# A decoder layer on eight cores: order of the first head group, load pieces of the first two weight units, and the last norm and store

### What is the reference?

```python
# block 1: decayed linear attention, 32 heads of 128, one set of four heads is a "group"
qkv = silu(x @ qkv_w.T);  gate = sigmoid(x @ gate_w.T)
attn = ((q @ k.T) * decay) @ v           # blockwise in the reference, whole here
x = layernorm(x + (gate * norm_w * rmsnorm(attn)) @ out_w.T)
# block 2: cross attention to ctx, 32 heads, 8 key/value heads, rope, mask, softmax
x = layernorm(x + softmax(rope(x @ Wq) @ rope(ctx @ Wk).T / sqrt(128)) @ (ctx @ Wv) @ Wo)
# block 3: silu-gated feed-forward, 1376 wide, integer weights times a scale
x = layernorm(x + ((silu(x @ Wg.T * s) * (x @ Wu.T * s)) @ Wd.T) * s)
```

### Which lines change?

Four things are changed. In group 0 TensorE makes the scores before the gate's product (in the other groups after it, as before). Units 0 and 1 (the first q and k) are loaded in two pieces of 512 KB with rows of 4 KB, in place of four of 256 KB with rows of 2 KB. Both tables are laid out anew. The last norm is one operation on all 512 columns in place of two on 256, and the result is stored in two halves of 64 rows, one issued by SyncE and one by ScalarE, in place of two halves of 256 columns, both by SyncE.

```diff
-PIECES = {0: [slice(k, k + 1) for k in range(KC)], 1: [slice(k, k + 1) for k in range(KC)],
-          2: [slice(0, 2), slice(2, 4)], 3: [slice(0, 2), slice(2, 4)]}
+PIECES = {n: [slice(0, 2), slice(2, 4)] for n in range(4)}
+ROW_HALVES = [slice(0, P // 2), slice(P // 2, P)]
...
-HI_AHEAD = {("v", 0): 8, ("gate", 0): 11, ("q", 1): 13, ("y_hi", 0): 15, ("k", 1): 16, ("v", 1): 17,
+HI_AHEAD = {("k", 0): 8, ("turned_q", 0): 10, ("v", 0): 14, ("gate", 0): 15, ("y_hi", 0): 17, ("turned_q", 1): 18,
+            ("v", 1): 24, ("gate", 1): 25, ("q", 2): 28, ("y_hi", 1): 30, ("k", 2): 31, ("turned_q", 2): 32,
...
-LO_AHEAD = {("k_t", 0): 8, ("probs", 0): 9, ("z", 0): 11, ("norm_w", 0): 12, ("y_lo", 0): 16, ("probs", 1): 19,
+LO_AHEAD = {("k_t", 0): 9, ("probs", 0): 11, ("z", 0): 13, ("y", 0): 15, ("y_lo", 0): 16, ("k_t", 1): 19,
...
-            for c, cols in enumerate(COLUMN_HALVES):
-                sp.wait_ge(normed, 3 + c)
-                sp.dma_start(out[:, cols], x_res[:, cols]).then_inc(stored, 16)
+            sp.wait_ge(normed, 3)
+            sp.dma_start(out[ROW_HALVES[0], :], x_res[ROW_HALVES[0], :]).then_inc(stored, 16)
             sp.wait_ge(stored, 32)
...
             mid_hi_of(F_PARTS - 1)
+            act.wait_ge(normed, 3)
+            act.dma_start(out[ROW_HALVES[1], :], x_res[ROW_HALVES[1], :]).then_inc(stored, 16)
...
-            for cols in COLUMN_HALVES:
-                nc.vector.tensor_scalar(x_res[:, cols], x_res[:, cols], mean_var[:, 0:1], inv[3][:, :],
-                                        ALU.subtract, ALU.mult).then_inc(normed, 1)
+            nc.vector.tensor_scalar(x_res[:, :], x_res[:, :], mean_var[:, 0:1], inv[3][:, :], ALU.subtract, ALU.mult)\
+                .then_inc(normed, 1)
...
-                project(("gate", g), x_parts)
-                scores(g)
-                if g >= 1:
+                if g == 0:
+                    scores(g)
+                    project(("gate", g), x_parts)
+                else:
+                    project(("gate", g), x_parts)
+                    scores(g)
                     output(("out", g - 1))
                 times_v(g)
```

More of the change, by code:

```diff
@@ L151 @@
-LO_AHEAD = {("k_t", 0): 8, ("probs", 0): 9, ("z", 0): 11, ("norm_w", 0): 12, ("y_lo", 0): 16, ("probs", 1): 19,
[L152 to L158, removed]
+HI_AHEAD = {("k", 0): 8, ("turned_q", 0): 10, ("v", 0): 14, ("gate", 0): 15, ("y_hi", 0): 17, ("turned_q", 1): 18,
+            ("v", 1): 24, ("gate", 1): 25, ("q", 2): 28, ("y_hi", 1): 30, ("k", 2): 31, ("turned_q", 2): 32,
+            ("gate", 2): 33, ("square", 2): 35, ("q", 3): 36, ("y_hi", 2): 37, ("k", 3): 39, ("turned_q", 3): 42,
+            ("v", 3): 43, ("gate", 3): 45, ("square", 3): 47, ("k", 4): 48, ("gate", 4): 55, ("k", 5): 56,
+            ("turned_q", 5): 57, ("v", 5): 58, ("gate", 5): 63, ("square", 5): 65, ("q", 6): 66, ("k", 6): 67,
+            ("turned_q", 6): 68, ("v", 6): 74, ("square", 6): 75, ("q", 7): 76, ("y_hi", 6): 77,
+            ("turned_q", 7): 78, ("gate", 7): 83, ("square", 7): 84, ("load_exp", 0): 89, ("y_hi", 7): 91,
+            ("vx", 0): 92, ("x_full", 1): 95, ("exps", 0): 97, ("turned_probs", 0): 101, ("exps", 1): 102,
+            ("exps", 2): 106, ("turned_probs", 2): 108, ("turned_probs", 3): 109, ("exps", 4): 112,
+            ("yx_hi", 3): 113, ("turned_probs", 4): 114, ("exps", 5): 115, ("exps", 6): 121,
+            ("turned_probs", 6): 122, ("yx_hi", 6): 123, ("turned_probs", 7): 124, ("x_hi", 2): 127,
+            ("f_gate", 0): 129, ("f_gate", 1): 134, ("f_gate", 2): 135, ("mid_hi", 2): 138}
@@ new lines @@
+LO_AHEAD = {("k_t", 0): 9, ("probs", 0): 11, ("z", 0): 13, ("y", 0): 15, ("y_lo", 0): 16, ("k_t", 1): 19,
+            ("probs", 1): 20, ("z", 1): 23, ("y", 1): 25, ("y_lo", 1): 30, ("rows", 0): 31, ("z", 2): 33,
+            ("y", 2): 34, ("y_lo", 2): 37, ("k_t", 3): 38, ("probs", 3): 39, ("z", 3): 42, ("y", 3): 45,
+            ("y_lo", 3): 47, ("k_t", 4): 48, ("probs", 4): 50, ("z", 4): 52, ("y", 4): 53, ("y_lo", 4): 54,
+            ("k_t", 5): 58, ("probs", 5): 59, ("z", 5): 62, ("y", 5): 63, ("y_lo", 5): 64, ("k_t", 6): 68,
+            ("probs", 6): 69, ("z", 6): 71, ("y", 6): 72, ("y_lo", 6): 76, ("k_t", 7): 77, ("ctx_lo", 0): 79,
+            ("z", 7): 83, ("y", 7): 84, ("rotated_kx", 0): 86, ("rope_scale", 0): 89, ("x_lo", 1): 91,
+            ("qx", 1): 92, ("capped", 0): 95, ("normalise", 0): 97, ("normalise", 1): 101, ("normalise", 2): 105,
@@ L159 @@
             ("normalise", 3): 107, ("normalise", 4): 109, ("yx_lo", 3): 110, ("normalise", 5): 112,
-            ("yx_lo", 4): 113, ("normalise", 6): 114, ("capped", 7): 115, ("normalise", 7): 116, ("yx_lo", 6): 123,
-            ("side_outx", 0): 124, ("normed", 2): 127, ("mid", 1): 134, ("mid", 2): 135, ("mid_lo", 2): 137,
-            ("sum", 3): 138}
+            ("sined_qx", 7): 113, ("normalise", 6): 115, ("normalise", 7): 116, ("yx_lo", 6): 122,
+            ("side_outx", 0): 123, ("normed", 2): 125, ("mid", 0): 130, ("mid", 1): 132, ("mid", 2): 135,
@@ L165, in unit_shape @@
+            ("mid_lo", 2): 137, ("sum", 3): 138}
 def unit_shape(n):
```

### What did one profiled run look like?

One profiled execution on the slowest core, in us unless ns is written; L12 is line 12 of the kernel. 1 busy time (PEld: TensorE's weight loads), 2 busy tenths in 40 slices (PEclk: granted clock), 3 DMA queues, 4 the chain that ended last, 5 costly groups with the idle time before them and its releaser, 6 DMA issues.

```text
span 268.9 us, 3452 instructions; the slowest of 8 cores (264.5 to 268.9 us)
## 1 busy us (share of the span) xinstructions
PE 254.9 (95%) x1209; PEld 196.8 (73%) x1209; DVE 215.8 (80%) x284; ACT 188.6 (70%) x324; POOL 9.8 (4%) x16
## 2 busy tenths in 40 slices
PE   5797899999999999999999999989999999999992
PEld 3344788888888888888888766757777777568982
DVE  1104799798989889889989889899899977788974
ACT  1774789796777987768887756389585966866620
POOL 0000000001510000000000200000000000000000
PEclk9798899999999999999999999999999999999999
DMA  5999999999999999999999989978286876283001
GB/s 60 328 291 310 349 341 342 333 347 344 330 342 338 344 327 320 323 353 332 340 333 345 334 301 331 373 205 291 91 324 201 260 241 244 110 312 117 2 0 39
DMA packets 12577, 72.93 MB, mean 271 GB/s; under 512 B 1792, under 2 KB 2304, under 8 KB 4624
## 3 DMA queue, kind: packets, MB, share of 16 engines
q1 hardware_dynamic: 11952, 72.29, 80.4%
q10 hardware_dynamic: 576, 0.35, 0.6%
q0 software_dynamic: 32, 0.07, 0.1%
HBM read 72.44 MB, written 0.26 MB: 270 GB/s over the span
## 4 chain that ended last, share of the span: by engine, by line
PE 75%; issue 10%; DMA 5%; DVE 4%; SPq 3%; ACT 2%; POOLq 0%; POOL 0%; DVEq 0%
PE proj L1029 41%; PE acc L1029 16%; PE turned_ps L1118 7%; DMA raw<-weights 5%; PE scores_ps L1140 3%; PE y_ps L1152 3%; SPq L385 3%; PE scores_ps L1216 2%; PE y_ps L1231 2%; DVE w_lo L663 1%; PE y_ps L1081 1%; PE scores_ps L1081 1%; ACT pb L578 1%; DVE rotated L859 1%; DVE neg_max L902 0%
## 5 line engine op out<-in xcount | busy, mean ns | idle before, releaser
L663 DVE TENSOR_TENSOR w_lo<-raw,w_hi 128x1024 fp32r<-128x1024 f32 (+2 forms) x118 | 137.3, 1202 | 15.5 <-ACT w_hi L437 15.0
L437 ACT ACTIVATE w_hi<-raw 128x1024 fp32r<-128x1024 f32 (+2 forms) x118 | 117.7, 1040 | 7.9 <-DMA raw<-weights 7.6
L1029 PE MATMUL proj<-w_hi,x_hi 128*128 128x512 f32 (+1 forms) x168 | 71.5, 426 | 2.2 <-DVE w_lo L663 2.0
L1029 PE MATMUL proj<-w_lo,x_hi 128*128 128x512 f32 (+1 forms) x168 | 65.7, 391 | 0.0
L1029 PE MATMUL proj<-w_hi,x_lo 128*128 128x512 f32 (+1 forms) x168 | 51.9, 391 | 0.0
L1029 PEld LDWEIGHTS proj<-w_hi,x_hi 128*128 128x128 f32 x168 | 31.8, 189 | 9.0 <-issue 4.1
L1029 PEld LDWEIGHTS proj<-w_hi,x_lo 128*128 128x128 f32 x168 | 31.7, 189 | 7.0
L1029 PEld LDWEIGHTS proj<-w_lo,x_hi 128*128 128x128 f32 x168 | 32.0, 190 | 6.4 <-issue 1.4
L1029 PE MATMUL proj<-raw,x_raw 128*128 128x512 f32 x32 | 16.1, 655 | 3.2 <-DMA x_raw<-x_t 3.2
L578 ACT ACTIVATE pb<-pb,neg_max 128x128 f32<-128x128 f32 x32 | 12.4, 391 | 5.2 <-DVE neg_max L902 5.2
L1029 PEld LDWEIGHTS proj<-raw,x_raw 128*128 128x128 f32 x32 | 6.6, 211 | 11.3 <-issue 6.5
(11 more groups left out here) (153 smaller groups left out, 360.7 us busy)
## 6 DMA issues: line engine op xcount, KB each, us to landing
raw<-weights SPq DMA_DIRECT2D x56, 1024.0 KB, 13.4
raw<-ffn_weights SPq DMA_DIRECT2D x6, 1024.0 KB, 5.8
raw<-weights SPq DMA_DIRECT2D x8, 256.0 KB, 8.1
raw<-weights SPq DMA_DIRECT2D x4, 512.0 KB, 12.6
raw<-ffn_weights SPq DMA_DIRECT2D x2, 704.0 KB, 4.0
raw<-ffn_weights SPq DMA_DIRECT2D x1, 768.0 KB, 4.2
x_raw<-x_t ACTq DMA_DIRECT2D x1, 256.0 KB, 7.6
ctx_raw<-ctx_t SPq DMA_DIRECT2D x1, 256.0 KB, 13.4
```

What stands on the lines that cost most here:

```text
L437: nc.scalar.activation(dst, src, ACT.Copy).then_inc(hi_done, 1)
L663: nc.vector.tensor_tensor(slot_rows(w_lo, n, rows), src, slot_rows(w_hi, n, rows).bitcast(FP32), ALU.subtract).then_inc(lo_done, 1)
L1029: ins = nc.tensor.matmul(bank, left, right, start=(first and m == 0), stop=(last and m == len(high + low) - 1))
```

### How long did it take before?

| what | value |
|---|---|
| time, median of 3 runs | 270.07 us (269.8 to 270.25) |
| the profiled execution: its own time, and the span of its slowest core (core 4) | 270.75 us, 268.9 us |
| spans of cores 0 to 7 | 265.3, 267.8, 264.9, 267.3, 268.9, 265.0, 264.5, 268.0 us |
| TensorE matmul busy | 254.9 us (95%) |
| VectorE busy | 215.8 us (80%) |
| ScalarE busy | 188.6 us (70%) |
| low parts, L663 (118 subtractions) | 137.3 us, mean 1202 ns |
| high parts, L437 (118 copies) | 117.7 us, mean 1040 ns |
| main DMA queue | 72.29 MB, 80.4% of 16 engines |

### What was expected?

The prediction took the kernel as bound by TensorE after its first 31 us, the end following group 1's start. Terms: 4.9 - 0.3 - 0.2 = +4.4 us, taken as +4.2, giving 274.3 us, range 272.0 to 276.2.

### What happened to the run time?

The edit cost 2.2% of the run time.

The changed kernel took 276.73 us (median), against 270.25 us for the kernel before in the runs beside it. The ratio of the comparable runs is 1.0216, with a 95% interval of 1.0187 to 1.0244: slower by about 2%, 5.8 us on 270.07. The profiled execution took 276.73 us; its slowest core, core 6, has a span of 274.9 us, 6.0 us more than 268.9.

The account below looks back on a forecast made before the run.

Parts of the forecast that it names:

- the end follows the start of group 1 one for one: Whole kernel after group 1's q product begins: the end comes 237.4 us (core 4) or 237.5 us (core 6) later.
- v is ready at 35.2 us: Group 0, ScalarE: third unit lands at 32.6, plus 2.0 and 0.6 us; products with v end near 36.4, 4.9 us later.
- the gate's product fits ahead of v even at a lower clock: Group 0, TensorE: the gate's product, from about 30 us, fits before the products with v and adds no time.
- the scores ahead of the gate give nothing: Group 0, TensorE: scores moved ahead start only near 28.9 us, waiting for copies, so the new order gains nothing.
- larger rows land 0.3 us sooner: Loads of the first two units: larger rows can bring all landings forward, taken as 0.3 us gained.
- the new end gives 0.1 to 0.3 us: End of the kernel: one norm operation and two store queues gain 0.1 to 0.3 us, entered as 0.2.
- the rounding of the sum from 4.4 down to 4.2: Total of the forecast: +4.4 us was taken as +4.2, the third landing being uncertain by half a microsecond.
- The way to the other side: Start of kernel: third unit lands by about 27.5 us, copies cost nothing, about 268 us; any faster result got 7%.

### Why the time went up, and where the prediction was right and wrong

**The cause.** Group 1 can't begin until group 0's products with v are done, and the new tables put ScalarE's copies of three later weight units ahead of taking v out of its bank. Each of these copies waits for a unit to land (26.05, 29.49 and 32.59 us on the slowest core), so v, taken at 23.85 us before, was taken at 34.50. The first of them also stands ahead of the turned q, and a subtraction that needs it ahead of the turned k: the scores began at 29.1 us, with the gate's product behind them at the lower clock, and ended as late as v. The start of group 1 went from 31.46 to 36.78 us, and as TensorE is full from there on, the end went with it. With both tables put back and all else of the change kept, the ratio to the kernel before fell from 1.0216 to 1.0027, and the start came back from 9.7 to 10.7 us behind its unit's landing to 4.1 to 4.9. With the tables alone put into the kernel before the ratio was 1.0291. The two waits stand side by side: with q, k and scores freed and only v held, the start stayed 9.9 to 11.2 us behind the landing; with v freed and q and k held it stayed 9.4 to 10.7 us behind on seven cores, and 7.9 on the one whose clock stayed up.

**That the end follows the start of group 1 one for one** was right: from that start to the last inverse root it took 233.8 us before and 233.9 us after. The many other moved entries of the tables, from group 1 on, taken together cost and gave nothing. It holds only while TensorE's clock is up: with the tables alone, where q's product of group 1 ran at the lower clock, the same stretch took 234.4 to 235.4 us.

**That v is ready at 35.2 us** was right to 0.1: it was out at 34.50 + 0.58 = 35.1 us on core 6. The third unit was estimated at 32.6 us and its copy began at 32.59. That it fits so closely is in part luck: on the other three cores with late landings that copy began at 31.2 to 31.6 us. The wait itself was right: with q, k and scores freed and v still held, the kernel took 277.4 us by the ratio (1.0270).

**That the gate's product fits ahead of v even at a lower clock** was wrong on five of the eight cores, the slowest among them. The scores start at 29.1 us as predicted (28.9), but they and the gate's product took 2.04 + 4.73 us, since TensorE had stood idle for 4.7 us and its clock was granted at 0.50 from 30 to 35 us. They ended at 35.9 us, not before v, and added about 0.8 us to the start (35.9 against 35.1). The start was predicted at 36.1 us (4.9 later, less 0.3 for earlier landings) and came at 36.8: 0.8 more for the gate's product and 0.3 more as the third unit landed no earlier than estimated, but 0.3 less as the products with v took 0.89 us and not 1.2.

**That the scores ahead of the gate give nothing** was wrong in the other direction. With the new tables and the old order the kernel took a ratio of 1.0291 (1.0244 to 1.0337) against 1.0216 (1.0187 to 1.0244) for the full change, though it had the shorter end. The gate's product placed behind the scores is the work that keeps TensorE going until v is there; without it TensorE idled 4.33 us, and the products with v and q's product after them took 2.05 and 3.95 us at the lower clock. The traces put the order at nearly 2 us: without it group 1 began 0.6 us later behind its landing (mean of eight cores, 10.8 against 10.2) and the stretch from there to the last inverse root took about 1.1 us more. But it is worth this only because of the wait that the tables made; with the old tables, the order kept, it shows no gain (1.0027, start 4.1 to 4.9 us behind the landing against 4.1 on seven of eight cores). The two kernels also differ in the load pieces, which were never changed alone.

**That larger rows land 0.3 us sooner** has some support, but isn't shown. No run had the pieces alone. The bytes moved in the first 26 us are, on the slower core of each pair, 244 to 249 GB/s before and 248 to 255 after; on the faster 292 to 297 before and 283 to 294 after. The copy of group 1's first unit, which waits for its landing, began on the mean of the four slower cores at 26.1 to 26.2 us in all three profiled kernels with the four small pieces, and at 25.2 to 25.7 us in all five with the two large ones. On the faster cores the two ranges overlap (22.4 to 23.3 and 22.8 to 23.8 us). So on the cores that set the time the large pieces go with landings that are 0.4 to 1.0 us sooner, from one profile of each kernel.

**That the new end gives 0.1 to 0.3 us** was wrong in sign: the end from the inverse root on is 3.6 us before and 4.2 to 4.4 us after, the same in a kernel with nothing but that change (4.3). The norm gained 0.2 us, the stores lost more: 2.4 to 2.5 and 2.7 to 2.8 us to landing instead of 1.8, and no half starts ahead of the other any more. Whether the 64 partitions, the 2 KB rows, or the two halves at the same instant make them slow wasn't separated. In timed runs of that end alone this doesn't show (1.0003, 0.9977 to 1.0029); 0.6 us is 0.2% of the time and lies inside the interval.

Together: 4.2 us were predicted, by the ratio 5.8 us were measured (275.9 us on 270.07), and by the spans the 1.6 us between them are the start of group 1 (0.7 more than predicted, for the gate's product above all), the end with the wrong sign (0.6 + 0.2), and the rounding of the sum from 4.4 down to 4.2. The size came out too small by more than a quarter, though the main wait was right. The way to the other side needed the third unit to land by 27.5 us; its copy began at 28.4 to 32.6 us on the eight cores.

### What carries over to other kernels?

An engine that runs in program order and waits for a transfer also holds back everything behind it: put a copy that waits for data not yet landed behind the operation that frees another engine, at the start of a kernel above all, where landings and not the engine set the pace. The Trainium skill ("PSUM — Partial Sum Buffer", Engine vs sequencer instructions) says the queues of ScalarE, VectorE and GpSimd are strictly first in, first out; the trace agrees for ScalarE: v lay ready from 22.7 to 34.5 us behind copies that waited for the DMA. Where two waits stand side by side, freeing one gives little: with only v freed, or only the scores, group 1 still began some 10 us behind its landing on nearly all cores. When two engines share such a schedule, move their entries together: copies delayed on ScalarE made a result of VectorE 5 us late when only ScalarE's table was changed. And ask of each hole on TensorE what runs right after it, since that work can run at half clock, as it did after holes of 4.33 and 4.66 us here.

### What did the runs show of the hardware?

Of each pair of cores (0 and 1, 2 and 3, 4 and 5, 6 and 7) one got less bandwidth in the first 26 us, before and after alike. The busy us, granted clock, DMA share and GB/s of this window on cores 0 and 1, of the kernel before:

```profile
0.00:26.00 26.00, 20.45 (x60) 11.60 (x60) 5.81 (x10) 16.02 (x43) 0.42 (x5) 0.93 0.91 296
0.00:26.00 26.00, 19.79 (x50) 10.75 (x51) 4.67 (x8) 13.85 (x41) 0.42 (x5) 1.00 0.89 249
```

In the changed kernel it was the other way round on this pair, 248 and 294 GB/s.

Which one of a pair it is changes between executions: cores 1, 3, 4 and 7 in the first profile, 0, 3, 5 and 6 in the second. It moves the landing of group 1's first unit by about 3 us (22.9 on core 6 against 26.2 on core 4 before), and in both profiles the slow four have the longest spans. That is far more than the 0.6 us of the new end, and the reason why landings of two profiles should be compared slow core with slow core.

The cores of one execution didn't get the same clock in this stretch either: in the changed kernel core 2 ran scores and gate at full clock after 3.09 us of idle time, and on core 1, after 3.97 us, the scores took 2.05 us.
